# Layer-norm sums in the edge sort: from VectorE's statistics instructions to ScalarE's accumulators

**Profile.** How to read it: one execution, slowest core, us unless ns; L and a number is a source line. 1 busy time by engine, 2 the same in 40 slices (tenths; PEclk the granted TensorE clock), 3 DMA queues, 4 the chain that set the end, 5 groups by cost and what they waited for, 6 DMA issues and landing times. The chain is left out here.

```text
span 3518.8 us, 56742 instructions
## 1 busy us (share of the span) xinstructions
PE 2897.4 (82%) x12723; PEld 1884.7 (54%) x12723; DVE 1915.9 (54%) x5199; ACT 938.8 (27%) x3785; POOL 2198.8 (62%) x2325
## 2 busy tenths in 40 slices
PE   7667777777769888888888888988888988887698
PEld 3344444444435555555555555655565665565387
DVE  9578888888845555555554444444444444444222
ACT  2222222222212222222221233333333333333100
POOL 5145454544557777777777777777777777775032
PEclk9777787787779999999999999999999999999799
DMA  5111111111134444444443444444444444443176
GB/s 169 53 34 39 34 38 36 37 37 34 34 105 118 119 120 120 118 120 120 120 120 111 125 130 133 135 134 130 137 133 133 133 134 132 135 132 97 51 228 186
DMA packets 206119, 373.92 MB, mean 106 GB/s; under 512 B 46376, under 2 KB 119490, under 8 KB 206078
## 3 DMA queue, kind: packets, MB, share of 16 engines
q0 software_dynamic: 101920, 247.37, 25.9%
q1 hardware_dynamic: 102002, 124.21, 10.9%
q10 hardware_dynamic: 2156, 1.87, 0.2%
HBM read 304.02 MB, written 69.24 MB: 106 GB/s over the span
## 5 line engine op out<-in xcount | busy, mean ns | idle before, releaser
L1223 POOL DMA_INDIRECT X<-message_rows,idxs x1764 | 1676.8, 951 | 562.6 <-issue 541.2
L1464 DVE TENSOR_SCALAR ohw<-ion,place_c,weight_c 128x128 f32<-128x128 f32 x1782 | 629.9, 362 | 1121.2 <-PE pacc L1327 1095.3
L1327 PE MATMUL pacc<-X,ohw 128*128 128x256 f32 x3528 | 1015.5, 398 | 149.6 <-DMA X<-message_rows,idxs 118.2
L1327 PEld LDWEIGHTS pacc<-X,ohw 128*128 128x128 f32 x3528 | 630.4, 194 | 512.6 <-issue 224.6
L643 POOL DMA_INDIRECT sorted_edges<-recs,pos x392 | 396.8, 1012 | 403.8 <-DVE recs L905 291.6
L1345 PE MATMUL pS<-wkv,xt 128*128 128x512 f32 x784 | 374.8, 601 | 28.2 <-DVE both_ L1516 28.1
L1289 ACT ACTIVATE shared<-pl,nmx 128x64 f32<-128x64 f32 x784 | 233.4, 323 | 546.5 <-DVE nmx L1572 546.5
L855 DVE TENSOR_REDUCE raw<-pr 128x4 int32<-128x392 f32 x392 | 215.0, 558 | 140.1 <-PE pr L743 138.5
L751 PE MATMUL pr<-ohb,after 128*128 128x392 f16 x343 | 146.0, 426 | 159.3 <-DVE raw L855 156.4
L1345 PEld LDWEIGHTS pS<-wkv,xt 128*128 128x128 f32 x784 | 146.0, 191 | 148.1 <-issue 94.2
L1420 PE MATMUL pS<-ya,shared 128*128 128x256 f32 x784 | 203.7, 384 | 5.9 <-DVE shared L1585 5.9
(11 more groups left out here) (288 smaller groups left out, 3730.5 us busy)
## 6 DMA issues: line engine op xcount, KB each, us to landing
X<-message_rows,idxs POOLq DMA_INDIRECT x1764, 2.8
xt<-xn_transposed SPq DMA_DIRECT2D x196, 128.0 KB, 2.4
slice_weights_t<-shared SPq DMA_DIRECT2D x98, 256.0 KB, 2.3
st<-slice_weights_t SPq DMA_DIRECT2D x98, 256.0 KB, 2.6
xn_transposed<-xnt SPq DMA_DIRECT2D x49, 256.0 KB, 2.2
message_rows<-ybb SPq DMA_DIRECT2D x49, 256.0 KB
out_x<-ob POOLq DMA_DIRECT2D x97, 128.0 KB, 2.0
big<-in_x SPq DMA_DIRECT2D x8, 1280.0 KB
```

What stands on the lines that cost most here:

```text
L1223: pool.indirect_dma_start(out=X[:, u, :], out_offset=None, in_=y_d, in_offset=bass.IndirectOffsetOnAxis(ap=idxs[:, u:u + 1], axis=0)).then ...
L1327: nc.tensor.matmul(pacc[:, r, 0:D], ohw[:, u, :], X[:, u, :], start=(u == 0), stop=(u == RT - 1)).then_inc(c_xfree[u], 1)
L1464: nc.vector.tensor_scalar(ohw[:, u, :], ion[:, :], place_c[:, bass.ds(t, 1)], weight_c[:, bass.ds(t, 1)], ALU.is_equal, ALU.mult).then_inc ...
```

**Starting point.**

| what | value |
|---|---|
| time, median of 3 (lowest, highest) | 3521.26 us (3519.91, 3539.22) |
| profiled execution: its time, and its span | 3521.08 us, 3518.8 us |
| busy over the span: TensorE, VectorE, ScalarE, GpSimd | 82%, 54%, 27%, 62% |
| busy in 100 us of the sort (550 to 650 us): TensorE, VectorE, ScalarE, GpSimd | 73.14, 82.06, 26.97, 49.97 us |
| TensorE clock granted there, as a share of full speed | 0.79 |
| VectorE's rank reduction waiting for the rank product, from 400 to 900 us | 76.6 us in 78 waits |
| first and last reciprocal of the layer norm in the sort | 146.6 us, 940.3 us |

**Reference program.**

```python
def _layernorm(x, axis=-1, eps=1e-05):
    m = jnp.mean(x, axis=axis, keepdims=True)
    v = jnp.var(x, axis=axis, keepdims=True)
    return (x - m) / jnp.sqrt(v + eps)
...
def _L0_gnn_ref(x, edge_row, edge_col, edge_val, weight, learnable_diag, bias):
    gathered = edge_val[:, None] * x[edge_col]
    e1 = jax.ops.segment_sum(gathered, edge_row, num_segments=N_NODES)
    e2 = e1 * (learnable_diag + 1.0)
    e4 = x - e2
    out = e4 @ weight + bias
    return out
...
xn = _layernorm(x, axis=-1)
x = x + _L0_gnn_ref(xn, src, dst, edge_weight, ...) + _L0_mix_ref(xn[None], ...)[0]
x = x + _L0_ffn_ref(_layernorm(x, axis=-1)[None], ...)[0]
```

**Patch.** The row sums of a pair of blocks are formed by two ScalarE copies with an accumulator, scaled to minus the mean by a third instruction, and the centred squares by two ScalarE Square passes whose bias is minus the mean. The root takes the sum of squares with a scale of 1/256. On VectorE the two statistics and two aggregating instructions go; the reciprocal and the shift stay. The copies and squares write their unneeded results to `xnb`, which the scaling overwrites later.

```diff
...
-        st6 = sb("st6b", [P, 2, 6])
-        mv = sb("mvb", [P, 2, 2])
+        xsum = sb("xsum", [P, 2])
+        nmean = sb("nmean", [P, 2])
+        xsq = sb("xsq", [P, 2])
...
+                def row_sums(q, par):
+                    if isinstance(q, int) and q == 3:
+                        act.wait_ge(b_xl, 16)
+                    later(act, b_tr, q)
+                    nc.scalar.sem_inc(passed, 1)
+                    for k in range(2):
+                        nc.scalar.activation(xnb[:, k, :], big[:, bass.ds(2 * q + k, 1), :].rearrange("p a b -> p (a b)"),
+                                             ACT.Copy, accum_out=xsum[:, k:k + 1]).then_inc(b_stat, 1)
+
+                def minus_means(q, par):
+                    act.wait_ge(b_stat, 5 * q + 2)
+                    later(act, b_ln, q)
+                    nc.scalar.mul(nmean[:, :], xsum[:, :], -1.0 / D).then_inc(b_stat, 1)
+
+                def squares(q, par):
+                    act.wait_ge(b_stat, 5 * q + 3)
+                    nc.scalar.sem_inc(passed, 1)
+                    for k in range(2):
+                        nc.scalar.activation(xnb[:, k, :], big[:, bass.ds(2 * q + k, 1), :].rearrange("p a b -> p (a b)"),
+                                             ACT.Square, bias=nmean[:, k:k + 1], accum_out=xsq[:, k:k + 1]).then_inc(b_stat, 1)
+
                 def root(q, par):
-                    act.wait_ge(b_stat, 4 * q + 4)
+                    act.wait_ge(b_stat, 5 * q + 5)
                     later(act, b_rstd, q)
-                    nc.scalar.activation(sd[:, :], mv[:, :, 1], ACT.Sqrt, bias=eps[:, 0:1]).then_inc(b_sd, 1)
+                    nc.scalar.activation(sd[:, :], xsq[:, :], ACT.Sqrt, scale=1.0 / D, bias=eps[:, 0:1]).then_inc(b_sd, 1)
...
-                pipeline(act, [(3.9, root), (5.5, fold_out), (6.0, normalise(0)), (6.5, normalise(1)), (8.5, xn_t), (11.0, y_out)]
+                pipeline(act, [(0.1, row_sums), (1.8, minus_means), (2.0, squares), (3.9, root), (5.5, fold_out), (6.0, normalise(0)), (6.5, normalise(1)), (8.5, xn_t), (11.0, y_out)]
...
-                def stats(k):
-                    def step(q, par):
-                        if isinstance(q, int) and q == 3:
-                            dve.wait_ge(b_xl, 16)
-                        nc.vector.bn_stats(st6[:, k, :], big[:, bass.ds(2 * q + k, 1), :].rearrange("p a b -> p (a b)")
-                                           ).then_inc(b_stat, 1)
-                    return step
-
-                def mean_var(k):
-                    def step(q, par):
-                        dve.wait_ge(b_stat, 4 * q + 2)
-                        nc.vector.sem_inc(passed, 1)
-                        nc.vector.bn_aggr(mv[:, k, :], st6[:, k, :]).then_inc(b_stat, 1)
-                    return step
-
...
-                    nc.vector.scalar_tensor_tensor(out=nmr[:, :], in0=mv[:, :, 0], scalar=-1.0, in1=rstd[:, :],
+                    nc.vector.scalar_tensor_tensor(out=nmr[:, :], in0=nmean[:, :], scalar=1.0, in1=rstd[:, :],
                                                    op0=ALU.mult, op1=ALU.mult).then_inc(b_ln, 1)
...
-                steps += [(0.8, stats(0)), (2.7, stats(1)), (3.2, mean_var(0)), (3.3, mean_var(1)), (4.7, inverse),
-                          (5.1, shift)]
+                steps += [(4.7, inverse), (5.1, shift)]
```

**Outcome.** Run time stayed within half a per cent, down by 0.38%.

| | before | after |
|---|---|---|
| time, median of 20 runs | 3533.04 us | 3519.36 us |
| lowest, highest | 3519.36, 3543.16 us | 3504.16, 3533.03 us |
| ratio, 95% interval | | 0.9962, 0.9946 to 0.9978 |
| start of the first and of the last rank reduction of the sort | 160.1, 962.6 us: 802.5 us | 160.6, 950.9 us: 790.3 us |
| first to last product of the output phase, profiled execution | 174.4 us | 186.9 us |

The ratio is worth about 13 us of 3533. VectorE reduces eight rank products a round; from the first such reduction of the sort to the last it took 12.2 us less, and that is the gain. The profiled execution after has a span of 3521.9 us, which is longer than the 3518.8 us of before, and must not be read as the change: its output phase, which the change does not touch, took 12.5 us more in that execution.

The account below looks back on a forecast made before the run. It took one chain to bound the sort: VectorE (about 82% busy) alternating with TensorE's rank products. Savings of 0.55 to 0.65 us a round over 49 rounds give about 29 us: 3492 us, range 3470 to 3511.

Parts of the forecast that it names:

- the two stretches in which TensorE waits for VectorE: Between rank reductions in each sort round: first statistics gives 0.2 to 0.35 us, the next stretch about 0.3 us.
- the 1.1 us taken off VectorE's queue: Four VectorE instructions a round, 1.35 us in all, counted as 1.1 us for overlap and a wait in the group step.
- the layer norm's reciprocal: VectorE's reciprocal at about 615.3 us, with ScalarE's root forecast done ahead of it, near 613.5.
- ScalarE's added work hides: ScalarE gets about 3.4 us a round, against 6.4 us a round idle waiting for the aggregates.
- shorter gaps on TensorE could only bring more of the high clock: TensorE in the sort: shorter gaps may raise the granted clock from 0.79, so products end sooner.
- up to 54 if the clock rose: Sort's 49 rounds: with more of the higher clock, up to 1.1 us a round comes out, 54 us.

**Why the prediction was wrong.**

**The direction and the mechanism on VectorE were right.** VectorE reduces eight rank products in each round of the sort (ranks 0 to 7 here). It was said that taking the four statistics instructions off VectorE would shorten the two stretches in which TensorE waits for VectorE, by 0.2 to 0.35 us and about 0.3 us, 0.55 to 0.65 us a round together. Measured over 42 steady rounds: 0.20 us between ranks 0 and 1 and 0.50 us between ranks 1 and 2, 0.70 us a round, the second more than forecast. It was also right that the rest of the 1.1 us taken off VectorE's queue would end as a wait for the next rank product: after the change that reduction waits 0.47 us for it in a round at 607 us. Two readings were off and bore on nothing: a steady round before the change takes 16.21 us, not 16.5, and the layer norm's reciprocal began at 615.99 us in the round that was read, not at about 615.3.

**ScalarE's added work hides, as said.** ScalarE's copies take 410 ns and its squares 502 ns, less than the 590 ns counted, and the accumulator reads 188 ns. With ScalarE's sums left out altogether the sort took 789.6 us between its first and last rank reduction, against 790.3 with them.
**The step that failed: that shorter gaps on TensorE could only bring more of the high clock, or leave it.** The prediction took the saving at two places of the round for the saving of the round (29 us, up to 54 if the clock rose), and gave a falling clock no place. From 400 to 900 us the granted clock fell from 0.78 to 0.75, and the main cause of the small gain is this: from rank 3 to rank 5 TensorE works without a pause and VectorE waits for it. That stretch takes 4.8 us in rounds where it lies wholly at 1.2 GHz, and 3.6 us in kernels whose clock was held at 2.4 GHz. After the change 4.22 us of it run at the low clock instead of 3.06, and it grew from 4.14 to 4.55 us. Of 0.70 us won, 0.41 us went there, and 0.28 us a round is what remained: 12.2 us over the sort, and 0.9962 of the time.

**The forecast time also started from a low base.** 3492 us was 29 us off 3521 us, the median of three executions; over twenty executions the median of the kernel before is 3533 us. The same 29 us off that base would be 3504 us, and 3519 us was measured. So the wrong step accounts for about 15 us of the miss and the base for 12.

**How it was shown.** With VectorE's statistics put back beside ScalarE's sums, the round was 16.21 us and the stretch from rank 3 to rank 5 4.13 us, as before the change: both the gain and the loss belong to the four VectorE instructions. With eight unread TensorE products added in one gap of the otherwise unchanged kernel before, the low clock moved nearly whole onto the stretch, which then took 4.76 us, and the kernel took 1.012 of its time, although VectorE did the same work and the round up to rank 3 kept its length. With fifteen such products in three gaps the clock stayed at 1.00 in both kernels; the stretch took 3.60 us in both, and the change then saved 0.83 us a round and 37.7 us of the sort. That is more than the 0.70 us above, because the low clock also slows the product that ends the stretch from rank 1 to rank 2: after the change that stretch takes 1.37 us, and 1.16 with the clock held up, as the rank products of this kind take 416 ns on average from 400 to 900 us, and 329 with the clock held up.

**What sets the low clock off.** In the traces TensorE idles 1.96 us between ranks 0 and 1 and 1.20 us between ranks 1 and 2 before the change (1.77 and 0.61 us after), and the low clock starts between ranks 1 and 3 before the change, between ranks 0 and 3 after it. The Trainium skill, "TensorE: Matmul & The Clock Gate", section "What's actually happening", says that the clock gate goes by how busy the engine has recently been and knows two levels; the traces agree, with 0.50 and 1.00 as the only levels (a share between them is the mean of a window) and 1.00 from 400 to 900 us once fifteen products stood in the gaps. After the change the idle is shorter, yet more of the round is at the low clock (7.96 of 15.93 us, before 6.75 of 16.21). The part of the stretch from rank 3 to rank 5 that lies at the low clock repeats, to about 0.1 us, every four rounds before and every three after, so clock and round run in a fixed pattern. Why they fall into just these patterns was not tried and stays open; the mean clock of the sort could not foretell it.

**What to carry to other kernels.**

A saving beside a TensorE that idles and bursts has to be priced twice: the time that the stretch itself gives back, and what the granted clock will be in the next stretch where TensorE never pauses. Read the clock for each stretch of a round, not as a mean: here a mean of 0.78 hid a stretch that took 3.5 us in one round and 4.8 us in another. Where a long TensorE stretch follows a gap, keeping the engine at work through the gap can be worth more than the saving, but filling only a part of it can also move the low clock onto the stretch and cost 1.2%. The same change was worth 12 us of the sort as it stood, 65 with eight added products a round in both kernels and 38 with fifteen; only in the last pair did the clock not differ.

**What the runs showed that was not expected.**

Fifteen unread products a round in TensorE's gaps made the kernel before faster by themselves, 0.9929 of its time, with the clock at 1.00 instead of 0.78: the sort's rank reductions span 776.0 us instead of 802.5. With eight in the first gap alone it was 34 us slower there (836.9 us).

The output phase, which no kernel here changes, takes two paces: from its first to its last product 174.4 us in the profiled execution before, 186.9 us after, 171.7 and 196.8 us in the pair with fifteen products, and 189.9 to 194.1 us in the four others. In the slower execution after, VectorE's sum waits mostly for the stores, in the faster one before mostly for the products. From 3340 to 3500 us, before:

```profile
DVE ob L1823 <- PE po L1802: 102.1, 79, 3.0
...
DVE ob L1823 <- DMA out_x<-ob: 20.0, 12, 2.7
```

and after:

```profile
DVE ob L1830 <- DMA out_x<-ob: 102.1, 50, 2.9
...
DVE ob L1830 <- PE po L1809: 21.4, 32, 3.0
```

The difference between the paces, 12.5 us in this pair and 25.1 us in the other, is as large as the change's own gain or larger and fits the spread of single times of one kernel (3504 to 3533 us after), so one execution's span cannot judge this change, while the length of the sort in its trace can. What chooses the pace was not tried.
